# Layer 1 of an interaction tower: VectorE's split tiles as one product of four PSUM tiles, one bank for the sums, two slots for the copies

## The diff under test

VectorE's four split tiles of a chunk, two in step 1 and two in step 2, become the four tiles of step 1, made by one product into four banks of PSUM, one rounding copy on ScalarE and one subtraction after the product of step 2. GpSimd's two tiles of step 1 move to step 2. The high and low parts of VectorE's tiles get buffers of their own, so that the four pairs of `zh`/`zl` serve GpSimd's tiles only. The banks come from the x copies (three slots to two) and from layer 1's sums (two banks to one; chunk 30 sums in layer 0's bank). The lane sum of layer 1 moves from after step 1 to after step 2. In the dense layers at the end two of the four tiles of the first, and the two of the second, lie in other banks.

```diff
 PERIOD = [
     dict(layer=1, n=0, products=[("S", 0, 4)], units=[("N", 0, 2), ("P", 2, 2)]),
-    dict(layer=1, n=1, products=[("V", 0, 2), ("S", 2, 2)], units=[("V", 0, 2), ("P", 2, 2)]),
-    dict(layer=1, n=2, products=[("S", 2, 2), ("V", 0, 2)], units=[("N", 2, 2), ("V", 0, 2)]),
+    dict(layer=1, n=1, products=[("V", 0, 4)], units=[("V", 0, 4)]),
+    dict(layer=1, n=2, products=[("S", 0, 4)], units=[("N", 0, 2), ("P", 2, 2)]),
...
-Z_AT = [0, 4, 6, 8, 12, 16, 20]
+Z_AT = [0, None, 4, 8, 12, 16, 20]
 Z_PERIOD = 24
 NZ = 16
-NX = 3
+NX = 2
 NPAIR = 4
 
-LOW_AFTER = {2: 1, 3: 2}
+LOW_AFTER = {2: 1}
 RELU0_AT, RELU1_AT = 1, 6
-SUM0_AT, SUM1_AT = 3, 1
+SUM0_AT, SUM1_AT = 3, 2
...
+        zvh, zvl = sb("zvh", [128, HB, COLS], f32r), sb("zvl", [128, HB, COLS], f32r)
...
-        zv = ps("zv", [128, 2, COLS])
+        zv = ps("zv", [128, HB, COLS])
         acc0 = ps("acc0", [128, COLS])
-        acc1 = ps("acc1", [128, 2, COLS])
-        top1 = [xr[:, 0, :], xr[:, 1, :], xr[:, 2, :], zv[:, 0, :]]
+        acc1 = ps("acc1", [128, COLS])
+        top1 = [xr[:, 0, :], xr[:, 1, :], zv[:, 0, :], zv[:, 1, :]]
+        top2 = zv[:, 2:4, :]
...
-                source = zv[0:p, :, :] if kind == "V" else z[0:p, z_slot(k, first):z_slot(k, first) + 2, :]
-                act.activation(zh[0:p, at, :, :], source, ACT.Copy).then_inc(high_done, 1)
+                if kind == "V":
+                    act.activation(zvh[:, :, :], zv[:, :, :], ACT.Copy).then_inc(high_done, 1)
+                else:
+                    act.activation(zh[0:p, pair_slot(it, k), :, :], z[0:p, z_slot(k, first):z_slot(k, first) + 2, :],
+                                   ACT.Copy).then_inc(high_done, 1)
...
+        def sums1(it, c):
+
+            return acc0 if is_int(it) and 2 * it + c == CHUNKS - 2 else acc1
+
...
-            dve.tensor_tensor(zl[:, at, :, :], zv[:, :, :], zh[:, at, :, :].bitcast(f32),
+            dve.tensor_tensor(zvl[:, :, :], zv[:, :, :], zvh[:, :, :].bitcast(f32),
                               ALU.subtract).then_inc(low_vector, 1)
...
-                    need(pe, direct1_done, 2 * cit + (q - 1))
+                    if acc_last := is_int(cit) and 2 * cit + q >= CHUNKS - 2:
+                        pe.wait_ge(hd_done, CHUNKS)
+                    need(pe, direct1_done, 2 * cit + (q - 1 if acc_last else q))
```

More of the change, by code:

```diff
@@ L154, in v_users, with pair_slot, part_users @@
     return {key: frozenset([0]) for key in events("V", it)}
[L157 to L162, removed]
+def pair_slot(it, k):
+    return events("P", it).index((k,)) % NPAIR
+def part_users(it):
+    return {(k, m): frozenset([pair_slot(it, k) if m == "P" else "V"]) for k, m in events("high", it)}
 def build(nc, idx_in, base_in, table, w0a_in, w0b_in, w1_in, b0_in, b1_in,
@@ L306, in round_high @@
                     continue
-                at = pair_slot(it, k, kind)
-                last = before(it, pair_users, (k, kind))
+                last = before(it, part_users, (k, kind))
                 if last is not None:
@@ L329, in finish_layer1 @@
             need(act, sum1_done, 2 * cit + (q - 1))
-            act.activation(direct1[:, q, :], acc1[:, q, :], ACT.Relu, bias=b1[:, :]).then_inc(direct1_done, 1)
+            act.activation(direct1[:, q, :], sums1(cit, q)[:, :], ACT.Relu, bias=b1[:, :]).then_inc(direct1_done, 1)
         def multiply(it, k, kind):
@@ L376, in low_by_vector @@
             dve = nc.vector
-            at = pair_slot(it, k, "V")
             dve.wait_ge(high_done, count("high", it, (k, "V")))
-            dve.tensor_tensor(zl[:, at, :, :], zv[:, :, :], zh[:, at, :, :].bitcast(f32),
+            dve.tensor_tensor(zvl[:, :, :], zv[:, :, :], zvh[:, :, :].bitcast(f32),
                               ALU.subtract).then_inc(low_vector, 1)
@@ L401, in low_by_pool @@
             first = [b for m, b, _ in units_of(it, k) if m == "P"][0]
-            at = pair_slot(it, k, "P")
+            at = pair_slot(it, k)
             pool.wait_ge(high_done, count("high", it, (k, "P")))
@@ L427, in contract @@
             raw, wh, wl, order = (raw0, w0h, w0l, ORDER0) if layer == 0 else (raw1, w1h, w1l, ORDER1)
-            acc = acc0[:, :] if layer == 0 else acc1[:, q, :]
+            acc = acc0[:, :] if layer == 0 else sums1(cit, q)[:, :]
             units = units_of(it, k)
@@ L450, in contract @@
                         continue
-                    at = pair_slot(it, k, kind)
-                    high, low = zh[0:p, at, b - first, :], zl[0:p, at, b - first, :]
+                    if kind == "V":
+                        high, low = zvh[:, b - first, :], zvl[:, b - first, :]
+                    else:
+                        at = pair_slot(it, k)
+                        high, low = zh[0:p, at, b - first, :], zl[0:p, at, b - first, :]
                     pe.matmul(acc, wh[:, place, :], high, start=start, stop=False)
@@ L675, in _ @@
                 act.wait_ge(top_mm, N1 // 128 + m + 1)
-                act.activation(a2[:, m, :], acc1[:, m, :], ACT.Relu, bias=bt2[:, m:m + 1]).then_inc(top_act, 1)
+                act.activation(a2[:, m, :], top2[:, m, :], ACT.Relu, bias=bt2[:, m:m + 1]).then_inc(top_act, 1)
             act.wait_ge(top_mm, N1 // 128 + N2 // 128 + 1)
@@ L735, in _ @@
                 for m in range(N2 // 128):
-                    mm = pe.matmul(acc1[:, m, :], wt2[:, t, m * 128:(m + 1) * 128], a1[:, t, :],
+                    mm = pe.matmul(top2[:, m, :], wt2[:, t, m * 128:(m + 1) * 128], a1[:, t, :],
                                    start=(t == 0), stop=(t == N1 // 128 - 1))
```

## The computation

```python
h0 = relu(einsum('bid,bjd,ijs->bsd', e, e, W0) + b0[None, :, None])          # 128 outputs
next_hidden, direct0 = h0[:, :64, :], h0[:, 64:, :]
direct1 = relu(einsum('bid,bjd,ijs->bsd', e, next_hidden, W1) + b1[None, :, None])
z = sum(concat([direct0, direct1], 1), -1)                                    # [512, 192]
h = concat([z, dense_ctx], 1)
y = relu(relu(h @ W_top1 + b_top1) @ W_top2 + b_top2) @ W_top3
```

## Where the time went without the edit

| | |
|---|---|
| median of 3 runs | 739.09 us |
| the profiled execution, its own time | 740.94 us |
| its span | 739.1 us |
| PE busy | 688.7 us, 93% |
| VectorE (DVE) busy | 611.9 us, 83% |
| GpSimd (POOL) busy | 602.0 us, 81% |
| ScalarE (ACT) busy | 415.8 us, 56% |
| PE's waits for VectorE's products | 42.0 us in 3 waits, all before 58 us |
| PE's waits for GpSimd's low parts | 5.6 us in 2 waits, before 96 us |
| mean granted clock of TensorE | 0.984 |

### Its profile

How to read it: one execution, slowest core, us unless ns; L and a number is a source line. 1 busy time by engine, 2 the same in 40 slices (tenths; PEclk the granted TensorE clock), 3 DMA queues, 4 the chain that set the end, 5 groups by cost and what they waited for, 6 DMA issues and landing times.

```text
span 739.1 us, 8517 instructions
## 1 busy us (share of the span) xinstructions
PE 688.7 (93%) x2276; PEld 432.3 (58%) x2276; DVE 611.9 (83%) x421; ACT 415.8 (56%) x548; POOL 602.0 (81%) x378
## 2 busy tenths in 40 slices
PE   0448889999999999999999999999999999999998
PEld 0114556666666666666666666666666666666664
DVE  1239869999999999999999999999999999997860
ACT  0205636566666556656666656756666655665442
POOL 5526699899999999999999999999999997666550
PEclk9977989999999999999999999999999999999999
DMA  5898999999999999888889888888889988744200
GB/s 141 184 194 179 216 207 231 212 203 210 206 207 207 207 217 199 192 199 192 197 196 216 198 197 186 194 183 202 192 192 210 210 197 196 172 103 97 58 0 1
DMA packets 78462, 133.04 MB, mean 180 GB/s; under 512 B 42526, under 2 KB 45854, under 8 KB 70382
## 3 DMA queue, kind: packets, MB, share of 16 engines
q1 hardware_dynamic: 67632, 127.40, 77.3%
q0 software_dynamic: 5120, 2.63, 2.2%
q10 hardware_dynamic: 5694, 2.83, 1.5%
HBM read 95.07 MB, written 4.20 MB: 134 GB/s over the span
## 4 chain that ended last, share of the span: by engine, by line
PE 87%; POOL 5%; DMA 5%; issue 2%; ACT 0%; ACTq 0%; SPq 0%; POOLq 0%
PE acc L448 38%; PE acc L453 16%; PE acc L454 15%; PE acc L455 15%; POOL rows L416 3%; DMA fields<-rows 3%; POOL zl L404 2%; DMA rows<-table_dram,idx 2%; PE acc L736 1%; DMA idx_base<-idx_base_dram 1%; PE xr L731 0%; PE xr L728 0%; PE acc L743 0%; PE zv L731 0%; PE zv L728 0%
## 5 line engine op out<-in xcount | busy, mean ns | idle before, releaser
L404 POOL TENSOR_TENSOR zl<-z,zh 128x1024 fp32r<-128x1024 f32 x186 | 443.2, 2391 | 49.2 <-ACT zh L316 45.5
L448 PE MATMUL acc<-z,raw 128*128 128x512 f32 (+1 forms) x728 | 349.7, 602 | 42.0 <-DVE z L373 42.0
L373 DVE TENSOR_TENSOR z<-xr,h 128x2048 f32<-128x2048 f32 (+1 forms) x160 | 297.4, 1860 | 35.6 <-ACT xr L299 19.2
L316 ACT ACTIVATE zh<-z 128x1024 fp32r<-128x1024 f32 x186 | 196.8, 1058 | 141.8 <-DVE z L373 99.4
L448 PEld LDWEIGHTS acc<-z,raw 128*128 128x128 f32 (+1 forms) x728 | 140.2, 193 | 148.0 <-issue 116.8
L453 PE MATMUL acc<-zh,w1h 128*128 128x512 f32 x384 | 204.1, 532 | 5.6 <-POOL zl L404 5.6
L373 DVE TENSOR_TENSOR z<-xr,r 120x2048 f32<-120x2048 f32 x64 | 126.4, 2015 | 40.8 <-DMA r<-fields 35.9
L454 PE MATMUL acc<-zh,w1l 128*128 128x512 f32 x384 | 152.9, 398 | 0.0
L455 PE MATMUL acc<-zl,w1h 128*128 128x512 f32 x384 | 152.8, 398 | 0.0
L416 POOL DMA_INDIRECT rows<-table_dram,idx_slot x130 | 124.9, 961 | 24.2 <-issue 21.4
L453 PEld LDWEIGHTS acc<-zh,w1h 128*128 128x128 f32 x384 | 73.1, 190 | 50.8 <-issue 28.7
(11 more groups left out here) (38 smaller groups left out, 220.0 us busy)
## 6 DMA issues: line engine op xcount, KB each, us to landing
x<-fields SPq DMA_DIRECT2D x32, 1280.0 KB, 8.6
h<-hd SPq DMA_DIRECT2D x128, 256.0 KB, 6.1
r<-fields SPq DMA_DIRECT2D x32, 768.0 KB
s<-fields SPq DMA_DIRECT2D x64, 192.0 KB
r<-fields SPq DMA_DIRECT2D x32, 192.0 KB
s<-fields SPq DMA_DIRECT2D x64, 48.0 KB
fields<-rows SPq DMA_DIRECT2D x27, 80.0 KB
rows<-table_dram,idx_slot POOLq DMA_INDIRECT x130
```

Source lines behind the costliest of these rows:

```text
L316: act.activation(zh[0:p, at, :, :], source, ACT.Copy).then_inc(high_done, 1)
L373: dve.tensor_tensor(to, x, other, ALU.mult).then_inc(mul_done, 1)
L404: pool.tensor_tensor(zl[0:p, at, :, :], z[0:p, z_slot(k, first):z_slot(k, first) + 2, :], zh[0:p, at, :, :].bitcast(f32), ALU.subtract).th ...
L448: mm = pe.matmul(acc, raw[:, place * S0:(place + 1) * S0], z[0:p, z_slot(k, b), :], start=start, stop=stop)
```

## A guess before measuring

The prediction took TensorE to bound the kernel in the loop, with a later operand moving only the end. From 739.1 us it added 3.6 for chunks 30 and 31, less 0.3 in chunk 0: 742.4 us, range 740.2 to 744.4.

## On the chip

The kernel needs nearly the same time, 0.48% more.

| | before | after |
|---|---|---|
| median of 20 runs each | 739.65 us | 742.77 us |
| all runs | 737.97 to 741.64 us | 740.63 to 746.02 us |
| ratio | | 1.0048, 95% interval 1.0039 to 1.0058 |
| the profiled execution, its own time | 740.94 us | 742.17 us |
| its span | 739.1 us | 740.3 us |

The change makes the kernel 0.48% slower, 3.1 us by the medians.

A forecast was written before the change was run, and what follows sets the result against it.

The forecast's parts named there:

- the sum: Whole kernel: 739.1 us plus 3.6 for chunks 30 and 31, less 0.3 for chunk 0, is 742.4 us.
- TensorE bounds the loop, and only a later operand can move the end: Loop: TensorE is busy in all 21 us at full clock; work taken from VectorE, ScalarE and pair ring is off the path.
- The low part comes 2.1 us later: VectorE's chain: low part about 8.9 us after the step-0 product starts, against 6.8 before.
- TensorE waits about 1.8 us in each of chunks 30 and 31: Last two chunks: slack of 0.46 us in chunk 30, so TensorE waits about 1.8 us; chunk 31 pays again.
- The wait for `z` slots is what holds VectorE: Chunks 30 and 31: the step-0 product waits for TensorE to release its `z` slots, so VectorE can't start earlier.
- The rivals: Follow-up alternatives: fewer copy slots, one bank for the sums, or the kernel's start cost the time; no chance given.
- The way to a faster kernel: Stalls half as long, GpSimd's 5.3 us stall of TensorE near 95 us shortened by 3: 737.5 us; faster by over 0.2%: 0.10.
- The granted clock: Behind the new stalls: a drop of the clock would cost more instead; no size or own chance given.
- The 0.3 us taken off for a short wait in chunk 0: Chunk 0: a short wait for GpSimd's low part falls away, taking 0.3 us off the time.

## Review

### Why the prediction was right

The prediction was 742.4 us, 3.3 us over the 739.1 us it started from; 742.77 us was measured, 3.1 us over 739.65. The direction, the place and the mechanism of the loss were right. The size was right within 0.2 us, in part because two errors in the sum offset each other (below).

A few words for what follows. The batch goes through TensorE in 32 chunks; the last three have no layer-0 steps among them, and 30 and 31 are the two that lose time. VectorE first makes the product for step 0 of a chunk and some products later the low part of its own four split tiles, which TensorE needs in step 1. A chunk in which TensorE waits for nothing takes 5.92 us from its first matmul to that of step 2.

**Main cause.** The change lengthens VectorE's chain in the two last chunks, where it has almost no slack. With the change, the stretch from chunk 29's first matmul to the dense layers takes 49.38 us on TensorE against 46.32 before, 3.06 us more, and the medians differ by 3.1 us. When only the order of the `z` slots in those two chunks was changed, so that VectorE's step-0 product no longer waits for TensorE, that stretch fell to 46.03 us and the kernel to 739.5 us, level with the kernel before (ratio 0.9992, interval 0.9974 to 1.0009).

**"TensorE bounds the loop, and only a later operand can move the end": held.** From chunk 2 to chunk 29 TensorE needs 557.28 us before and 557.27 after, 20.64 us a chunk, at full clock. The 11.7 us that VectorE saves are off the path. The saving itself: one four-tile product takes 2.29 us, two two-tile ones took 1.22 and 1.23. The Trainium skill, "VectorE: DVE Perf Modes", section on the TRN2 errata, says that a single large tile pays the SBUF latency between instructions once and many small tiles pay it each. This trace agrees in direction: VectorE has 96 instructions fewer, and they save 11.7 us of its busy time, 0.12 us each.

**"The low part comes 2.1 us later": held.** From the start of the step-0 product to the end of the subtraction it took 8.88 us in chunk 30 (683.16 to 692.04) against 6.82 before. In the loop 1.4 us of the 3.7 us of slack were left, which is why the loop lost nothing.

**"TensorE waits about 1.8 us in each of chunks 30 and 31": right in mechanism, too large in size.** The prediction's own figures, 2.1 us later less 0.46 us of slack, give 1.6 us; it doesn't say where the rest of its 1.8 comes from. The slack was 0.65 us besides: TensorE was held 0.19 us earlier in the chunk by GpSimd's low part of step 0, which hangs on the same step-0 product, and so it reached VectorE's tiles at 692.72 and not at 692.53. After the change the wait for VectorE's low part cost 1.58 us in each of the two chunks: the first matmul on it came 1.48 us after the place where the matmul before would have let it start (707.44 + 0.23 to 709.15 in chunk 31, by the 0.23 us from start to start of such matmuls), and the one behind it 0.34 us later instead of 0.23. With GpSimd's 0.19 us a chunk took 7.69 and 7.68 us, 1.77 over its free 5.92. Waits for GpSimd of 0.30 and 0.18 us stood there before the change as well (6.22 and 6.10 us). The net cost was 1.47 + 1.58 = 3.05 us, where the sum had 3.6.

**"The wait for `z` slots is what holds VectorE": shown from both sides.** With slots that are free, in those two chunks alone, the loss was gone. With slots that TensorE releases one step of 3.12 us later, TensorE was late by 4.89 us in each of the two chunks instead of 1.77, and the kernel took 748.04 us (4 runs).

**The rivals fell.** The change's two copy slots, its single bank for layer 1's sums and its separate buffers, with the old two-tile operations, took 738.93 us, ratio 0.9986 (0.9966 to 1.0006). The new order of slots alone, without the change, took 738.59 us, so it doesn't bring 3 us by itself. The way to a faster kernel, GpSimd's early stall of TensorE cut by 3 us, did not come: that wait measured 5.26 us before and 5.14 after. The granted clock did not drop behind the new waits: it stands at full in the stretches from 680 us on.

**The 0.3 us taken off for a short wait in chunk 0: not shown.** A 0.32 us wait of TensorE for GpSimd's low part in chunk 0 is absent in the trace after. But two other traces with the four-tile product, which run the same steps up to chunk 29, have such a wait in chunk 0, of 1.40 and 0.63 us, so the change doesn't take it away. TensorE then waits for GpSimd in chunk 1 either way, until 95.12 us before and 94.45 after, behind a transfer for which GpSimd waits until 92.45 and 91.78. That these 0.3 us were taken off made up, by luck, for half of the 0.55 us by which the two waits were put too high.

### What to carry to other kernels

An operand's slack has to be read in each stage, not as an average: here a chain that grew by 2.1 us was free from chunk 2 to chunk 29, where the loop had 3.7 us of slack, and cost 1.5 us in each of the two last, where a ring of slots tied its start to the consumer's progress. Merging small operations saves the engine time but makes the first result wait for the whole; where the consumer is close behind, count the latency from the gate to the last element. When the loop loses steps at the end, look at how the slots are handed out there too: the ring kept a place for layer-0 steps that the last chunks don't have, and closing that gap took the loss away (739.5 us with the change in place).

### What was not expected

One execution differs from the next by more than the whole effect: in 20 executions of the kernel after the span ran from 738.8 to 744.0 us. Where they differ is seen only in those that were traced: three kernels that run the same steps up to chunk 29 reached chunk 2 at 114.76, 114.58 and 113.76 us, with a loop of the same length. One thing that differs in the start is the clock. The matmuls that follow GpSimd's stall near 95 us run at the lower of the two clock levels for a while, one float32r matmul in 0.63 us instead of 0.39. Before the change that lasted from 95.7 to 100.8 us and after it from 95.0 to 97.2 us; the mean granted clock from 92 to 111 us was 0.82 and 0.91:

```profile
92.00:111.00 19.00, 15.88 (x46) 10.83 (x47) 12.63 (x9) 6.36 (x9) 17.48 (x12) 0.82 0.93 207
```

```profile
92.00:111.00 19.00, 16.55 (x53) 10.91 (x53) 13.46 (x7) 7.59 (x10) 17.94 (x11) 0.91 0.95 208
```

The first row is before, the second after. The three traces with the four-tile product reached chunk 29 at 671.0 to 672.0 us and the three with two-tile products at 673.8 to 674.2 us, but the medians show no such gain: they differ by 3.1 us between before and after, as the end alone does. The earlier start goes with the executions that happened to be traced: before the change that one took 1.3 us more than its median (740.94 against 739.65) and after it 0.6 us less (742.17 against 742.77), 1.9 of the 2.1 us by which the two reach chunk 29 apart. The other traces go the same way, 2.5 and 1.8 us over their medians with two-tile products, 1.1 and 0.8 under with the four-tile one. So a shorter start is not shown to be an effect of the change.

The profile's idle time understates how late an operand is: before TensorE's first matmul on VectorE's low part in chunk 31 it gives 1.31 us, since the matmul before the wait is drawn until its modelled end. The starts of the matmuls give 1.48 us at that place (707.44 + 0.23 to 709.15). Shorter waits vanish: the 0.19 us that GpSimd's low part costs in chunk 30, before and after, stands in no idle time at all.
